# Another order of lookups, layers, gram pieces and fill loads in a DLRM interaction kernel

### Which function is being tuned?

```python
e = jnp.stack([tbl_0[ids[:, 0]], tbl_1[ids[:, 1]], ..., tbl_25[ids[:, 25]]], axis=1)   # B x 26 x 128
combined = jnp.concatenate([e, r_dense_x[:, None, :]], axis=1)                         # B x 27 x 128
interact = jnp.einsum('bfd,bgd->bfg', combined, combined)
z = interact[:, triu_i, triu_j]                                                        # B x 351
h = jnp.concatenate([z, r_dense_x], axis=1)                                            # B x 479
h = jnp.maximum(h @ W_top1 + b_top1, 0.0)                                              # 479 x 512
h = jnp.maximum(h @ W_top2 + b_top2, 0.0)                                              # 512 x 256
y = h @ W_top3                                                                         # 256 x 1
```

### Which lines change?

In a round, pairs 3 and 4 of the lookups are cut into halves that alternate with first-layer blocks; the four gram pieces of tile 0 move behind the first layer and alternate with the rows of tile 1 and the second layer; the samples of tile 0 follow all of these. The last half lookup for the next chunk now comes after the last gram piece, the third layer and the samples of tile 1. In the fill, tables 1 to 3 are asked for earlier, the ids of fields 2 to 9 and the last layer's weights later, and the ids, `b_top2` and `W_top3` are laid out on the host so that a partition reads one run. Gather instructions wait by unit and not by tile. The waits for split weights stand in the first use of each layer.

```diff
@@ -187,26 +187,32 @@
         pairs, layer1s = of(-1, "pairs", range(N_P)), of(-1, "layer1", range(M1))
         layer2s, layer3s = of(-1, "layer2", range(M2)), of(-1, "layer3", range(TILES_PER_CHUNK))
         START = (rows_of(0, 0) + both(2) + rows_of(0, 1) + of(0, "dense vector") + pairs[:2]
-                 + both(3) + pairs[2:] + both(4))
-        for r in range(GR):
-            START += layer1s[r:r + 1] + grams_of(0, r)
-        ROWS = between(rows_of(1, 0) + layer2s[:1] + rows_of(1, 1) + layer2s[1:] + rows_of(1, 2), samples_of(0, 0))
+                 + look_up(3, 0) + pairs[2:] + look_up(3, 1) + looked_up(3) + layer1s[:1]
+                 + look_up(4, 0) + layer1s[1:2] + look_up(4, 1) + looked_up(4) + layer1s[2:])
+        ROWS = (grams_of(0, 0) + rows_of(1, 0) + grams_of(0, 1) + layer2s[:1] + rows_of(1, 1) + grams_of(0, 2)
+                + layer2s[1:] + rows_of(1, 2) + grams_of(0, 3) + samples_of(0, 0))
         AHEAD = []
         for r in range(GR):
-            AHEAD += look_up(r // 2, r % 2, 1) + grams_of(1, r) + (layer3s + of(0, "dense parts") if r == 1 else [])
+
+            half = look_up(r // 2, r % 2, 1)
+            AHEAD += half + grams_of(1, r) if r < GR - 1 else layer3s + of(0, "dense parts") + grams_of(1, r) + half
         AHEAD += looked_up(0, 1) + looked_up(1, 1)
-        ROUND = START + ROWS + AHEAD + samples_of(0, 1)
+
+        at = AHEAD.index((0, "gram", 1, GR - 1)) + 1
+        AHEAD[at:at] = samples_of(0, 1)
+        ROUND = START + ROWS + AHEAD

         split = lambda first, last: of(0, "split", range(first, last))
         fetch = lambda *n: of(0, "fetch", n)
         FILL = (onehots(0, 2) + split(0, 2) + onehots(2, RING) + split(2, 4)
-                + of(0, "dense vector") + of(0, "dense parts") + both(0) + split(4, 6) + both(1) + rows_of(0, 0)
+                + both(0) + split(4, 6) + of(0, "dense vector") + of(0, "dense parts") + both(1) + rows_of(0, 0)
                 + split(6, 8) + both(2) + rows_of(0, 1) + split(8, 10) + fetch(0, 1) + both(3) + both(4))
         weights = lambda n: of(0, "weights", [n])
-        FIRST = (FILL + grams_of(0, 0) + weights(0) + grams_of(0, 1) + weights(1) + fetch(2, 3) + grams_of(0, 2)
-                 + rows_of(1, 0) + grams_of(0, 3) + weights(2) + weights(3) + fetch(4, 5)
-                 + between(rows_of(1, 1) + weights(4) + weights(5) + rows_of(1, 2), samples_of(0, 0))
-                 + [step for step in AHEAD if step[0] >= 0 and step[1] != "dense parts"] + samples_of(0, 1))
+        FIRST = (FILL + rows_of(1, 0) + grams_of(0, 0) + grams_of(0, 1) + weights(0) + weights(1) + fetch(2, 3)
+                 + rows_of(1, 1) + grams_of(0, 2) + grams_of(0, 3) + samples_of(0, 0) + rows_of(1, 2)
+                 + weights(2) + weights(3) + fetch(4, 5)
+                 + [step for step in AHEAD if step[0] >= 0 and step[1] != "dense parts"]
+                 + weights(4) + weights(5))

         own = lambda steps: [(chunk + 1, *step) for chunk, *step in steps]
         late = samples_of(0, 1)
@@ -243,15 +249,15 @@
                      w2_lo[:, 2 * c:2 * c + 2, :],
                      w2[2 * c * P:(2 * c + 2) * P, :].rearrange("(c p) h -> p c h", c=2)) for c in range(2)]

-        def transposed(s, chunks):
-
-            return TRS * (chunks - 1) + TR_USE["rows", s, len(UNITS[s]) - 1] + 1
+        def transposed(s, u, chunks):
+
+            return TRS * (chunks - 1) + TR_USE["rows", s, u] + 1


         HALVES = [(0, 6), (6, NL)]

         def ids_of(a, b, chunk):
-            return lookup_ids[a:b, bass.ds(chunk * NCOL, NCOL)].unsqueeze(0).to_broadcast([P, b - a, NCOL])
+            return lookup_ids[chunk, a * NCOL:b * NCOL].unsqueeze(0).to_broadcast([P, (b - a) * NCOL])

         block = ctx.enter_context(nc.Block())

@@ -259,7 +265,7 @@
         def _(sp):
             def load_ids_bc(h, chunk):
                 a, b = HALVES[h]
-                sp.dma_start(ids_bc[:, a:b, :], ids_of(a, b, chunk)).then_inc(ids_bc_loaded[h], 16)
+                sp.dma_start(ids_bc[:, a:b, :].rearrange("p t n -> p (t n)"), ids_of(a, b, chunk)).then_inc(ids_bc_loaded[h], 16)

             def load_next_ids_bc(h, i):

@@ -294,10 +300,12 @@

             load_idx(0, 0)
             load_table(0)
+            load_table(1)
             load_idx(1, 0)
-            load_table(1)
+            load_table(2)
+            load_table(3)
             load_dense(0)
-            for n in range(2, NL):
+            for n in range(RAWS, NL):
                 load_table(n)
             load_next_idx(0, 0)
             load_next_ids_bc(0, 0)
@@ -325,11 +333,12 @@
             pool.iota(row_no_i[:], pattern=[[1, KT]], base=0, channel_multiplier=KT).then_inc(row_no_done, 1)

             def gather_tile(i, s, first=False):
-                if not first:
-                    pool.wait_ge(tr_ready, transposed(s, i))
                 pool.wait_ge(idx_loaded[s], 16 * (i + 1))
                 pool.sem_inc(pool_gate)
                 for u, unit in enumerate(UNITS[s]):
+                    if not first:
+                        pool.wait_ge(tr_ready, transposed(s, u, i))
+                        pool.sem_inc(pool_gate)
                     for f in unit:
                         pool.indirect_dma_start(
                             out=rows[s][:, f, :], out_offset=None, in_=tables[IN_SLOT[f]][:, :],
@@ -417,6 +426,8 @@

             def layer1(i, m):
                 if m == 0:
+                    if i == 0:
+                        pe.wait_ge(raw_w_split, N_P + 1)
                     pe.wait_ge(dense_ready, i + 2)
                     tower_evacuated(i, AT_1)
                 o = tower_bank(i, AT_1 + m)[:, 0:NCOL]
@@ -430,6 +441,8 @@

             def layer2(i, m):
                 if m == 0:
+                    if i == 0:
+                        pe.wait_ge(raw_w_split, len(WEIGHTS))
                     tower_evacuated(i, AT_2)
                 o = tower_bank(i, AT_2 + m)[:, 0:NCOL]
                 for c in range(M1):
@@ -457,6 +470,8 @@

             def layer3(i, s):
                 if s == 0:
+                    if i == 0:
+                        pe.wait_ge(weights_loaded, 16 * 2)
                     tower_evacuated(i, AT_3)
                 o = tower_bank(i, AT_3)
                 for c in range(M2):
@@ -479,8 +494,6 @@

             pe.wait_ge(pads_ready, 5)
             take_round(0, [0, 1], first=True, steps=FIRST)
-            pe.wait_ge(raw_w_split, len(WEIGHTS))
-            pe.wait_ge(weights_loaded, 16 * 2)
             for i in range(1, CHUNKS - 1):
                 take_round(i, [-1, 0, 1])
             take_round(CHUNKS - 1, [-1, 0], steps=LAST)
@@ -598,9 +611,16 @@
             def relu(out, src, bias=0.0):
                 return nc.scalar.activation(out, src, ACT.Relu, bias=bias)

+            def load_first_ids(a, b, loaded):
+                act.dma_start(ids_bc[:, a:b, :].rearrange("p t n -> p (t n)"), ids_of(a, b, 0)).then_inc(loaded, 16)
+
             def split_table(i, n):
                 act.wait_ge(raw_loaded[n % RAWS], 16 * (n // RAWS + 1))
                 copy(table_hi[:, n].rearrange("p k d -> p (k d)"), raw[n % RAWS]).then_inc(raw_hi, 1)
+                if n == 0:
+                    load_first_ids(2, 6, ids_bc_loaded[0])
+                elif n == 2:
+                    load_first_ids(6, NL, ids_bc_loaded[1])

             def fetch_weights(i, n):
                 raw_part, _, _, src = WEIGHTS[n]
@@ -610,6 +630,9 @@
                 else:
                     act.wait_ge(raw_w_split, n - 1)
                 act.dma_start(raw_part, src).then_inc(raw_w_loaded[n % 2], 16)
+                if n == len(WEIGHTS) - 1:
+                    act.dma_start(w3_sb[:], w3).then_inc(weights_loaded, 16)
+                    act.dma_start(b2_sb[:], b2).then_inc(weights_loaded, 16)

             def split_weights(i, n):
                 act.wait_ge(raw_w_loaded[n % 2], 16 * (n // 2 + 1))
@@ -681,11 +704,7 @@
                         elif stage in stages:
                             stages[stage](i + chunk, *at)

-            for a, b, loaded in ((0, 2, ids_bc_first), (2, 6, ids_bc_loaded[0]), (6, NL, ids_bc_loaded[1])):
-                act.dma_start(ids_bc[:, a:b, :], ids_of(a, b, 0)).then_inc(loaded, 16)
-            with nc.allow_non_contiguous_dma(reason="biases and W_top3 one value per partition"):
-                act.dma_start(w3_sb[:], w3.rearrange("(c p) o -> p (c o)", p=P)).then_inc(weights_loaded, 16)
-                act.dma_start(b2_sb[:], b2.rearrange("(c p) -> p c", p=P)).then_inc(weights_loaded, 16)
+            load_first_ids(0, 2, ids_bc_first)
             for b in range(2):
                 act.sem_inc(tr_evac)
                 act.sem_inc(gram_evac[b])
@@ -709,8 +728,9 @@
         arrays[f"in_{name}"] = a
         aps[name] = nc.dram_tensor(f"in_{name}", a.shape, _mybir.dt.from_np(a.dtype), kind="ExternalInput").ap()

-    order = _np.ascontiguousarray(inputs["ids"]).reshape(P, -1, FIELDS)[:, :, LOOKED_UP].transpose(2, 1, 0)
```

(12 more changed lines are left out.)

### What does the profiler show before the change?

The page is one execution under the profiler, slowest core; times in us unless marked ns, Lnnn a source line. Parts: engine busy times, 40 slices in busy tenths (PEclk is TensorE's granted clock), DMA queues, the critical chain, the costliest instruction groups (busy, mean ns, idle before and its releaser), DMA issues.

```text
span 385.0 us, 14666 instructions
## 1 busy us (share of the span) xinstructions
PE 336.1 (87%) x6320; PEld 316.9 (82%) x6320; DVE 289.3 (75%) x1157; ACT 149.7 (39%) x257; POOL 263.0 (68%) x263
## 2 busy tenths in 40 slices
PE   0387757899998999899998989899998999899957
PEld 0376656899998989798998979798998999899846
DVE  5499974999469957899489937898589946972341
ACT  2266035243433444353525334443426342344512
POOL 5777777778777787777777877777777877750000
PEclk9999886989999999999999999999999999999969
DMA  4966353243125322233224312333225222210000
GB/s 115 336 194 176 126 142 110 55 96 71 44 59 87 81 59 58 74 88 84 52 73 94 71 49 56 79 86 84 54 70 98 65 51 57 65 48 5 2 2 3
DMA packets 25441, 31.00 MB, mean 81 GB/s; under 512 B 7745, under 2 KB 19521, under 8 KB 25377
## 3 DMA queue, kind: packets, MB, share of 16 engines
q0 software_dynamic: 8192, 16.79, 17.1%
q1 hardware_dynamic: 14224, 11.10, 11.7%
q10 hardware_dynamic: 2960, 2.17, 2.1%
HBM read 30.03 MB, written 0.01 MB: 78 GB/s over the span
## 4 chain that ended last, share of the span: by engine, by line
PE 71%; DVE 19%; DMA 4%; issue 3%; ACT 3%; SPq 0%
PE tr_ps L360 31%; DVE onehot L522 13%; PE gram_ps L385 12%; PE tr_ps L371 6%; PE tower_ps L407 6%; PE tower_ps L409 5%; PE tower_ps L408 5%; DMA work<-in_lookup_tbl 3%; DVE table_lo L491 3%; PE tower_ps L463 2%; DVE work L537 2%; PE tower_ps L403 1%; ACT vecs L596 1%; ACT work L596 1%; PE tr_ps L407 1%
## 5 line engine op out<-in xcount | busy, mean ns | idle before, releaser
L334 POOL DMA_INDIRECT rows<-in_tbl,idx x256 | 262.2, 1024 | 79.9 <-issue 76.5
L522 DVE TENSOR_SCALAR onehot<-ids_bc,row_no 128x256 fp32r<-128x256 int16 x640 | 195.3, 378 | 16.4 <-PE tr_ps L360 13.6
L360 PE MATMUL tr_ps<-onehot,table_hi 128*128 128x256 f32 x640 | 163.8, 295 | 23.9 <-DVE table_lo L491 18.5
L360 PE MATMUL tr_ps<-onehot,table_lo 128*128 128x256 f32 x640 | 157.4, 285 | 0.0
L360 PEld LDWEIGHTS tr_ps<-onehot,table_hi 128*128 128x128 f32 x640 | 124.2, 194 | 27.4 <-issue 18.8
L360 PEld LDWEIGHTS tr_ps<-onehot,table_lo 128*128 128x128 f32 x640 | 124.4, 194 | 0.0
L596 ACT ACTIVATE vecs<-tr_ps 128x512 f32<-128x512 f32 (+1 forms) x80 | 69.0, 876 | 82.9 <-PE tr_ps L360 72.0
L596 ACT ACTIVATE work<-gram_ps 128x208 f32<-128x208 f32 x64 | 34.6, 540 | 84.7 <-PE gram_ps L385 82.5
L537 DVE STREAM_TRANSPOSE work<-work 128x32 f32<-128x32 f32 x416 | 52.6, 192 | 9.9 <-ACT work L596 9.9
L385 PE MATMUL gram_ps<-vecs 128*26 128x26 f32 x4096 | 54.1, 192 | 6.5 <-issue 4.6
L385 PEld LDWEIGHTS gram_ps<-vecs 128*26 128x26 f32 x4096 | 44.6, 104 | 18.0 <-issue 5.6
(11 more groups left out here) (55 smaller groups left out, 248.7 us busy)
## 6 DMA issues: line engine op xcount, KB each, us to landing
work<-in_lookup_tbl SPq DMA_DIRECT2D x8, 512.0 KB, 5.8
rows<-in_tbl,idx POOLq DMA_INDIRECT x256
ids_bc<-in_lookup_ids SPq DMA_DIRECT2D x7, 384.0 KB, 7.0
ids_bc<-in_lookup_ids SPq DMA_DIRECT2D x7, 256.0 KB
dense_next<-in_x_cols SPq DMA_DIRECT2D x8, 128.0 KB
raw_w<-in_lookup_tbl SPq DMA_DIRECT2D x2, 512.0 KB, 9.3
raw_w<-in_w_rows ACTq DMA_DIRECT2D x3, 256.0 KB, 4.9
ids_bc<-in_lookup_ids ACTq DMA_DIRECT2D x2, 256.0 KB, 7.2
```

The lines of the kernel that those rows point to most:

```text
L334: pool.indirect_dma_start(out=rows[s][:, f, :], out_offset=None, in_=tables[IN_SLOT[f]][:, :], in_offset=bass.IndirectOffsetOnAxis(ap=idx[ ...
L360: last = nc.tensor.matmul(tr_ps[n % 2][:, t, 0:NCOL], part[:, 2 * p + t, d * KD + k, :], onehot[:, step % RING, k, t, :], start=first_k an ...
L522: made = nc.vector.tensor_scalar(onehot[:, step % RING, k, t, :], ids_bc[:, 2 * p + t, :], row_no[:, d * KD + k:d * KD + k + 1], None, ALU ...
```

### How long did it take before?

| | before |
|---|---|
| median of 3 runs | 386.87 us (386.47 to 387.79) |
| profiled execution: its own time | 386.82 us |
| span of its trace | 385.0 us |
| TensorE matmul (PE) busy | 336.1 us, 87% |
| VectorE (DVE) busy | 289.3 us, 75% |
| ScalarE (ACT) busy | 149.7 us, 39% |
| GpSimd (POOL) busy | 263.0 us, 68% |
| one-hots on VectorE, L522 | 195.3 us, x640 |
| chain that ended last | PE 71%, DVE 19%, DMA 4%, issue 3%, ACT 3% |

### What was expected?

TensorE was taken to pace the rounds, with VectorE the close second at 41.1 us a round. 386.9 - 7 (rounds) - 3.5 and 4 (fill) - 0.5 (drain) gave about 372 us, likeliest 373, range 367 to 381.

### Faster or slower?

The kernel now needs 2.8% more time.

The changed kernel took 397.29 us (median of 4 runs, 394.82 to 400.5) against 387.16 us (386.47 to 387.79) for the kernel before on the same chip: a ratio of 1.0284, with a 95% interval of 1.0238 to 1.0331. It is 10 us slower. The profiled execution took 400.5 us, the longest of the four, with a span of 398.3 us.

What follows compares the result with a forecast made beforehand.

Steps and rivals of the forecast that it cites:

- the fill: Kernel start: earlier table and compact or deferred loads save 3.5 us; grams and rows ahead of weights give back about 4.
- shorter rounds: Full rounds: 1.1 us off each 42.2 us round, 7 us over about six and a half rounds.
- the drain: End of the kernel: barely changes, perhaps 0.5 us gained.
- TensorE has about 6 us left behind VectorE's chain: In a round, after the last hidden-layer subtraction: about 6 us of second layer, grams and rows, making 41.1 us with 0.6 evacuation.
- the close second: VectorE in a round: its chain from first sample transposes to last hidden-layer subtraction takes 34.5 us, just behind TensorE.
- the 1.5 us stop that opens a round: TensorE's wait for ScalarE before row transposes: half a lookup, about 2.0 us, covers it; without it a round takes 40.7.
- The rival named in the prediction: Rounds: first samples make one-hots late and hold the second layer; rounds 43.7 us, kernel about 390 us; chance of slower 0.04.

### Why was the prediction wrong?

The prediction put the changed kernel at 373 us, in a range of 367 to 381, by shorter rounds and a shorter fill. It took 397.3 us against 387.2 for the kernel before.

**The main cause.** VectorE paces the changed rounds. It makes the one-hots for TensorE's lookups and the low parts for its layers, in one fixed order, and the change moved TensorE's demands for them forward while it put more one-hot and sample work ahead of them. The number that shows it: with three one-hot operations a step instead of four from the second chunk on (part of the lookups is then not computed rightly), and every list unchanged, the changed kernel fell from 397.3 to 372.8 us, its rounds from 44.7 to 41.2 us; the same cut in the kernel before gave 3.2 us (386.6 to 383.4), with rounds of 42.2 and 42.0 us. (A part of the 24.5 us is not the rounds': the run with the cut has no long gather in its fill, the changed kernel's trace has one.)

**Where the profiled runs differ.** The span grew by 13.3 us, from 385.0 to 398.3 (the changed kernel's profiled run was the longest of its four). The third pairs' low part in an early and in the last round, first before, then after:

```profile
133.87 0.41 DVE L491 TENSOR_TENSOR pairs_lo<-tower_ps,pairs_hi 95x256 fp32r<-95x256 f32 x1
...
343.97 0.41 DVE L491 TENSOR_TENSOR pairs_lo<-tower_ps,pairs_hi 95x256 fp32r<-95x256 f32 x1
...
128.64 0.41 DVE L504 TENSOR_TENSOR pairs_lo<-tower_ps,pairs_hi 95x256 fp32r<-95x256 f32 x1
...
350.71 0.41 DVE L504 TENSOR_TENSOR pairs_lo<-tower_ps,pairs_hi 95x256 fp32r<-95x256 f32 x1
```

The changed kernel is 5.2 us ahead at the first of these marks, needs 12.0 us more for the five rounds to the next, and 6.6 us more from there to the end.

**Which part of the order does it.** Two moves put VectorE in front, and each is enough. With the new fill and the new end of a round kept in all four kernels:

| | gram pieces and samples of tile 0 early | late, behind the first layer |
|---|---|---|
| whole lookups, then the first layer | 380.1 us, rounds of 42.7 | 400.9 us, rounds of 45.9 |
| half lookups alternating with it | 391.2 us, rounds of 44.5 | 397.3 us, rounds of 44.7 (the change) |

The two do not add: late samples cost 20.8 us with whole lookups and 6.1 us with halves; halves cost 11.1 us with early samples and save 3.6 us with late ones. They feed one chain. Halves alone already give rounds of 44.5 us, and the late samples then add only 0.2 us a round; the rest of their 6.1 us lies in the drain and perhaps in the fill (below). With whole lookups and late samples two of the five rounds hold about 4 us each at a granted clock of 0.61 and 0.63, behind stops of TensorE, and took 46.9 and 47.2 us; the changed kernel has one such stretch (0.83 from 124 to 134 us) and one round of 45.2 us. (With early samples, halves also have two gram pieces between layer blocks where whole lookups have one; that difference was not priced by itself. The 397.3 us were measured beside 387.2 us for the kernel before, the others beside 386.5.)

**Where one changed round's 44.5 us go.** Tile 0's samples must wait for the last of its gram pieces. Those used to lie among the first-layer blocks; now they end with the last row transposes, so VectorE idles 8.1 to 8.5 us there. Then come, without a pause, 3.45 us of samples, six one-hot steps in 7.5, the second samples in 3.4, six more steps in 7.6, two pairs' low parts, two steps and the third pairs' low part: 25.5 us from 148.95 to 174.47 us. TensorE's first layer starts at 174.57, and first layer, two half lookups, gram pieces, rows and second layer take it until the samples start again at 193.42, 18.85 us later. 25.5 + 0.1 + 18.85 = 44.5.

**The step that failed: that TensorE has about 6 us left behind VectorE's chain.** The prediction saw that VectorE would be the close second and added up its busy time from the samples to the last hidden-layer subtraction, 34.5 us, then 6 us of TensorE and 0.6 of evacuation, 41.1 in all. The durations were right (3.45 us of samples, 1.25 us a one-hot step); the place where the chain hands over was wrong. It hands over already at the third pairs' low part, after 25.5 us, and 18.85 us of TensorE's own work follow. A sum of one engine's work between two points is a lower bound only; here the real path crosses earlier. The rounds, forecast 1.1 us shorter, became 2.5 us longer (44.7 against 42.2).

**Right in kind, wrong as a gain: the 1.5 us stop that opens a round.** TensorE's wait for ScalarE before the first row transposes of a round did vanish, as forecast. But the half lookup that fills it brings its two one-hot steps behind tile 1's samples, so that six steps instead of four stand before the pairs on VectorE. With only this end of a round and the new fill, the kernel took 380.1 us with rounds of 42.7 us; with the fill alone 377.3 us and rounds of 41.9 us. The move lost 2.8 us, where the forecast had the rounds gain 7 us in all.

**Right, and undersized: the fill.** The forecast was 3.5 us before the second table and 4 us after 44 us, 7.5 in all. The fill alone gave 386.5 - 377.3 = 9.2 us. The one-hots behind the second table started at 10.75 us instead of 15.71, 5.0 us earlier, and the later idle times of 5.44 and 2.34 us on VectorE went. The earlier request for the tables, the ids and weights in one run, and the order of grams and rows were not tried one by one. In the changed kernel's profiled run part of this was lost again: one gather took 6.96 us and TensorE then waited 5.5 us for rows. The kernel with whole lookups and late samples has such a gather too (6.91 us at the same place), and the four other kernels with the new fill have none in their traces, so it comes and goes with the same fill. Whether it is what parts the runs of the changed kernel, two near 395 and two near 400 us, cannot be told from one trace.

**Not foreseen: the drain.** The forecast had 0.5 us gained there. From the end of the third pairs' low part of the last round to the end of the trace there were 385.0 - 344.4 = 40.6 us before and 398.3 - 351.1 = 47.2 us after. About 2.6 us of that is place alone: behind that point TensorE has two half lookups left, 3.8 us, where it had the last 1.2 us of one before. The dense vector's low part now stands behind tile 0's late samples on VectorE, and TensorE waits 2.9 us for it where it waited 0.4. With the samples early and the halves kept this wait was 0.4 us too and the drain took 43.9 us, so the late samples cost 3.3 us of the drain. Behind the wait TensorE is at half clock. TensorE's first product behind that wait, and below it windows of the changed kernel (us; busy us and instructions of PE, PEld, DVE, ACT, POOL; granted clock, DMA share, GB/s):

```profile
373.31 0.58 PE L416 MATMUL tr_ps<-dense_hi,w_hi 128*128 128x256 f32 x1 [2.88 <-DVE dense_lo L504]
```

```profile
368.30:373.30 5.00, 2.13 (x130) 1.97 (x113) 3.77 (x28) 2.05 (x5) 0.00 (x0) 0.85 0.01 3
373.30:378.30 5.00, 4.99 (x169) 4.21 (x173) 0.00 (x0) 1.06 (x2) 0.00 (x0) 0.50 0.01 3
```

After 5 us in which TensorE was busy for 2.13, the granted clock of the next 5 us is 0.50, the 1.2 GHz level, and the gram pieces and layer steps from 373.31 to 379.39 take 6.1 us. Before, the same pieces took 4.9 us, from 361.64 to 366.55, and in the window from 361 to 366 us of that trace the granted clock is 1.00, the 2.4 GHz level. The Trainium skill, page "TensorE: Matmul & The Clock Gate", section "What's actually happening", has the same two levels, and the lower one after idling; by that rule, the trace agrees.

**The rival named in the prediction is what happened, in kind.** It said that the first samples make the one-hots late and hold the second layer, with rounds of 43.7 us and about 390 us in all. It stood at a chance of 0.04 with no row against it except the sum that was wrong. What was held was the pairs and the first layer rather than the second, and rounds were 44.7 us. It also named only the late samples; the alternation, which alone makes the rounds as long, it did not name.

### What carries over to other kernels?

Where one engine paces and a second is not far behind (here rounds of 42.2 us with 34 us of VectorE's work in them: 179.0 us busy in the 222 us from 110 to 332), do not sum one engine's work over a round: follow the list of steps and find the first thing that the other engine wants from it, because all that the other engine has left from there on is added whole. A task moved out of an engine's idle stretch leaves the idle stretch empty and lengthens a busy one; before "covering" a 1.5 us stop with a step, count what that step asks of the engine behind. And to find the pace-setter, cut a quarter of its repeated work in both orders: 24.5 us against 3.2 us settles what a table of VectorE's busy shares (73% after, 75% before) hides.

### What did the runs show of the hardware?

An indirect gather on GpSimd takes 0.94 us and the next starts 0.30 us later, 1.25 us each and 40 us for the 32 of a chunk; after the first few microseconds these run almost without a pause to the last chunk in the kernel before, so no order of the other engines could make the rounds much shorter than about 40 us. A few single gathers take much longer: 4.69 to 4.71 us four times before, 6.96 us once after.

Ordinary gathers slow VectorE's one-hots, and long ones do not. With a gather running every 1.25 us, 24 one-hot operations take 7.4 to 7.6 us in the changed kernel. Behind its last gather, which ended at 340.40 us, the same series takes 6.38 us. And beside each of the five long gathers VectorE runs at that faster pace. Below, a long gather of the kernel before with its series, a series of that kernel beside gathers of 0.94 us, and the series of the changed kernel behind its last gather:

```profile
93.12 4.69 POOL L334 DMA_INDIRECT rows<-in_tbl,idx  x1 [0.30 <-issue]
92.72 4.28 DVE L522 TENSOR_SCALAR onehot<-ids_bc,row_no 128x256 fp32r<-128x256 int16 x16
...
176.26 5.00 DVE L522 TENSOR_SCALAR onehot<-ids_bc,row_no 128x256 fp32r<-128x256 int16 x16
...
341.65 6.38 DVE L535 TENSOR_SCALAR onehot<-ids_bc,row_no 128x256 fp32r<-128x256 int16 x24
```

By these rows an ordinary gather costs the one-hots beside it about 0.2 us (an estimate: (7.5 - 6.38) / 6 gathers), while a long gather costs them nothing and waits itself: the one at 93.12 us ends at 97.81, when VectorE's unbroken stretch ends (97.79), and the one of 6.96 us, from 56.61 to 63.57 us, ends 0.1 us behind a series of 24 one-hot operations from 57.07 to 63.46 us. The Trainium skill, page "SBUF — State Buffer", section "SBUF: two separate sides", says that GpSimd cannot write the descriptors of its own DMAs while VectorE runs an operation in a two-port mode, because the two engines share a pair of ports that only one can hold. The long gathers and the series beside them fit that; but most gathers ran in 0.94 us beside equally long one-hot series (38.87 to 48.89 us), so the trace bears the rule out only in part, and what picks the slow gather stays open.
